# New queue orders in two FP4 feed-forward layers, their fill, and the attention norm between them

### Which function is being tuned?

```python
def fp4_quant_dequant(x):                 # blocks of 16 along the last dim
    xb = x.reshape(..., K // 16, 16)
    scale = maximum(max(abs(xb)) / 6.0, 1e-12)
    idx = searchsorted(_MID, abs(xb / scale))
    return _GRID[idx] * sign(xb) * scale

def _L0_ffn_ref(x, w_gate, w_up, w_down):  # inner width 352
    gate, y = fp4_linear(x, w_gate), fp4_linear(x, w_up)   # both operands quantized
    return fp4_linear(silu(gate) * y, w_down)

def _L0_attn_ref(x, ...):
    xn = rsqrt(sum(x * x) + EPS) * x * gamma * dim ** 0.5
    q, k, v, a, g = xn @ wq, xn @ wk, xn @ wv, xn @ wa, xn @ wg
    a = polar(sigmoid(abs(a)), angle(a))                   # complex
    y = associative_scan(lambda l, r: (r.a * l.a, r.a * l.kv + r.kv), (a, k * v))
    return (q * real(y) * silu(g)) @ wo

x = x + 0.5 * _L0_ffn_ref(_layernorm(x), ...)
x = x + _L0_attn_ref(_layernorm(x), ...)
x = x + 0.5 * _L0_ffn_ref(_layernorm(x), ...)
```

### Which lines change?

- POOL runs `value(d)` ahead of `fp4(d-1)` in each step of both layers. For that the negative scale gets three buffers by round, and DVE's wait for an earlier `fp4` moves from the first scale instruction to the second and becomes one round looser.
- ACT runs both silus of a step ahead of the square. PE runs the up-projection ahead of the transposes of a step.
- The fill of the first layer is reordered on all engines: DVE runs step 0 ahead of the rounding of the third batch and of the down weights; 36 idle transposes go ahead of PE's first work. In the second layer DVE's hidden product 0 and POOL's `value(0)` move ahead of the last chunk's norm.
- The attention's norm goes from DVE to ACT. The first four normed pairs use the free 256 columns of the narrow rounds' buffers and are transposed with those rounds; the first projection runs ahead of the transposes of rounds 6 and 7.

```diff
 # PE
             def ffn_step(f, s):
-                if f == 0 and s == PAIRS - 1:
-                    turn_a(0)
+                if s + 3 < PAIRS:
+                    up_mm(f, s + 3)
                 turn(f, s)
-                if f == 0 and s == PAIRS - 1:
-                    project(0)
                 if s + 3 < PAIRS:
                     gate_mm(f, s + 3, 1)
-                    up_mm(f, s + 3)
                 down_mm(f, s)
...
-            for s in range(PAIRS):
+            for s in range(PAIRS - 2):
                 ffn_step(0, s)
-            turn_a(1)
+            project(0)
+            turn(0, PAIRS - 2)
+            turn(0, PAIRS - 1)
+            down_mm(0, PAIRS - 2)
+            down_mm(0, PAIRS - 1)
             for i in range(1, PAIRS):
-                if i + 1 < PAIRS:
-                    turn_a(i + 1)
                 project(i)
+                if i + 3 < PAIRS:
+                    turn_a(i + 3)
 # ACT
+            def norm_a(i):
+                act.wait_ge(norm_ready, 2 * (CHUNKS + i + 1))
+                slot = q_slot(0, PAIRS - AHEAD + i)
+                for t in range(2):
+                    tile = 2 * i + t
+                    out = q_fp4[:, slot, t * D:(t + 1) * D] if i < AHEAD else a_norm[:, tile * D:(tile + 1) * D]
+                    nc.scalar.activation(out, x_tok[:, tile, :], ACT.Identity, scale=norm_scale[:, tile:tile + 1],
+                                         bias=norm_shift[:, tile:tile + 1]).then_inc(a_normed, 1)
...
             def ffn_step(f, s):
-                if f == 0 and s == PAIRS - 1:
-                    copy_a(0)
                 copy(f, s)
+                if f == 0 and s + AHEAD >= PAIRS:
+                    copy_a(s + AHEAD - PAIRS)
                 if s + 3 < PAIRS:
                     silu_gate(f, s + 3, 1)
+                if s + 4 < PAIRS:
+                    silu_gate(f, s + 4, 0)
+                if f == 0 and 0 <= s + AHEAD + 1 - PAIRS < AHEAD:
+                    norm_a(s + AHEAD + 1 - PAIRS)
                 if s + 2 < PAIRS:
                     square(f, s + 2)
-                norm_later(f, s + 4)
-                if s + 4 < PAIRS:
-                    silu_gate(f, s + 4, 0)
 # POOL
             def ffn_step(f, d):
+                if d < PAIRS:
+                    value(round_of(f, d), q_slot(f, d), *cols_of(d))
                 if 1 <= d <= PAIRS:
                     fp4(round_of(f, d - 1), q_slot(f, d - 1), *cols_of(d - 1))
                 if f == 0 and 4 <= d:
                     attn_norm_scale(d - 4)
-                if d < PAIRS:
-                    value(round_of(f, d), q_slot(f, d), *cols_of(d))
 # DVE, in scales()
-                wait(dve, q_fp4ed, q - 1)
                 nc.vector.tensor_scalar(q_inv[:, slot, a:b], q_amax[:, slot, a:b], 4 * SIXTH * TIE_DOWN,
                                         4 * SCALE_MIN * TIE_DOWN, ALU.mult, ALU.max).then_inc(q_scaled, 1)
-                nc.vector.tensor_scalar(q_nscale[:, slot, a:b], q_amax[:, slot, a:b], -4 * SIXTH, -4 * SCALE_MIN,
+                wait(dve, q_fp4ed, q - 2)
+                nc.vector.tensor_scalar(q_nscale[:, q % 3, a:b], q_amax[:, slot, a:b], -4 * SIXTH, -4 * SCALE_MIN,
                                         ALU.mult, ALU.min).then_inc(q_scaled, 1)
 # DVE, the fill and the first layer's rounds
             w_value()
-            for n in range(2, LOADS):
-                dve.wait_ge(x_in[n], 16)
-                chunk_stats(0, n)
+            ffn_step(0, 0)
+            batch_rounding(0, 2)
             w_add()
             w_subtract()
             w_fp4()
-            batch_scales(0, 2)
-
+            dve.wait_ge(x_in[3], 16)
+            chunk_stats(0, 3)
+            ffn_step(0, 1)
...
-            batch_rounding(0, 2)
-            for d in range(PAIRS):
+            for d in range(2, PAIRS + 1):
                 ffn_step(0, d)
-            norm_a(0)
-            norm_a(1)
-            ffn_step(0, PAIRS)
...
+            from_psum(0)
             ffn_step(0, PAIRS + 1)
```

More of the change, by code:

```diff
@@ L388, in project @@
                     mm = nc.tensor.matmul(psum[:, bank[slot], half * N:(half + 1) * N], proj_w[:, w, :],
-                                          a_T[:, slot, :], start=True, stop=True)
+                                          a_T[:, i % AHEAD, :], start=True, stop=True)
                 mm.then_inc(projected, 1)
@@ L412, in ffn_step, with turn_weights @@
                     gate_mm(f, s + 4, 0)
-            pe.wait_ge(ident_ready, 1)
-            pe.wait_ge(w_fp4ed, 1)
-            for m in range(2):
+            def turn_weights(m):
                 for c, (at, n) in enumerate(CH):
@@ L420, in _ @@
                 mm.then_inc(w_turned, 1)
+            pe.wait_ge(ident_ready, 1)
+            pe.wait_ge(w_valued, 1)
+            for n in range(36):
+                nc.tensor.transpose(psum[:, DN, 0:P], ident[:, :], ident[:, :])
+            pe.wait_ge(w_fp4ed, 1)
+            turn_weights(0)
             pe.wait_ge(h_pad, 1)
             turn_batch(0, 0)
+            turn_weights(1)
+            pe.wait_ge(w_ready, 1)
+            gate_mm(0, 0, 0)
             pe.wait_ge(w_ready, 2)
-            gate_mm(0, 0, 0)
-            gate_mm(0, 0, 1)
             up_mm(0, 0)
             turn_batch(0, 1)
-            turn_down_weights()
+            gate_mm(0, 0, 1)
             gate_mm(0, 1, 0)
@@ L573, in _ @@
             square_batch(0, 0)
-            turned_weights()
-            copy_batch(0, 0)
             square_batch(0, 1)
[L577 to L580, removed]
             norm_x(0, 2, 0, 0)
             norm_x(0, 3, 0, PD)
-            down_weights()
+            turned_weights(0)
+            copy_batch(0, 0)
+            turned_weights(1)
+            silu_gate(0, 0, 0)
+            copy_batch(0, 1)
+            silu_gate(0, 0, 1)
+            norm_later(0, 0)
+            silu_gate(0, 1, 0)
             square_batch(0, 2)
-            silu_gate(0, 1, 0)
+            square_weights(2, GU_COLS, W_COLS)
             silu_gate(0, 1, 1)
-            copy_batch(0, 2)
-            norm_later(0, 0)
             norm_later(0, 1)
             square(0, 0)
+            copy_batch(0, 2)
             silu_gate(0, 2, 0)
+            down_weights()
             silu_gate(0, 2, 1)
             norm_later(0, 2)
+            silu_gate(0, 3, 0)
             square(0, 1)
-            silu_gate(0, 3, 0)
             norm_later(0, 3)
-            for s in range(PAIRS):
+            for s in range(PAIRS - 2):
                 ffn_step(0, s)
+            norm_a(3)
+            copy(0, PAIRS - 2)
+            copy_a(2)
             take(0)
-            copy_a(1)
+            copy(0, PAIRS - 1)
+            copy_a(3)
+            norm_a(4)
+            norm_a(5)
             for i in range(1, PAIRS):
-                if i + 1 < PAIRS:
-                    copy_a(i + 1)
                 take(i)
+                if i + 3 < PAIRS:
+                    copy_a(i + 3)
+                if i + 5 < PAIRS:
+                    norm_a(i + 5)
             act.wait_ge(kv_ready, PAIRS)
@@ L740, in _, with products @@
                                     ).then_inc(gamma_ready, 1)
-            for c in range(2, CHUNKS):
-                layer_norm_scale(0, c)
+            layer_norm_scale(0, 2)
             value_batch(0, 2)
+            ffn_step(0, 0)
             fp4_batch(0, 2)
-            for d in range(PAIRS + 4):
+            layer_norm_scale(0, 3)
+            for d in range(1, PAIRS + 2):
                 ffn_step(0, d)
-            for i in range(PAIRS):
+            def products(i):
                 at, slot = slice(i * N, (i + 1) * N), i % 2
@@ L756, in _ @@
                                         ).then_inc(q_gate_ready, 1)
+            products(0)
+            ffn_step(0, PAIRS + 2)
+            ffn_step(0, PAIRS + 3)
+            for i in range(1, PAIRS):
+                products(i)
             def sine_kv(c):
@@ L781, in _ @@
             fp4_batch(1, 0)
+            value_batch(1, 1)
             layer_norm_scale(1, 2)
-            value_batch(1, 1)
+            fp4_batch(1, 1)
+            ffn_step(1, 0)
             layer_norm_scale(1, 3)
-            fp4_batch(1, 1)
-            for d in range(PAIRS + 1):
+            for d in range(1, PAIRS + 1):
                 ffn_step(1, d)
@@ L881, in ffn_step @@
                     attn_stats(d - 3)
+            def ffn_step(f, d):
+                if d < PAIRS:
+                    hidden(f, d)
+                after_hidden(f, d)
             def weights(n, a, b):
@@ L1076, in _ @@
             batch_rounding(1, 1)
+            hidden(1, 0)
             add_attn(3)
-            for d in range(PAIRS + 3):
+            after_hidden(1, 0)
+            for d in range(1, PAIRS + 3):
                 ffn_step(1, d)
```

96 lines of the change are left out of this document (50 added, 46 removed).

### Where does the old version spend its time?

How to read it: one execution, slowest core, us unless ns; L and a number is a source line. 1 busy time by engine, 2 the same in 40 slices (tenths; PEclk the granted TensorE clock), 3 DMA queues, 4 the chain that set the end, 5 groups by cost and what they waited for, 6 DMA issues and landing times.

```text
span 250.9 us, 2236 instructions
## 1 busy us (share of the span) xinstructions
PE 133.8 (53%) x601; PEld 97.9 (39%) x601; DVE 185.8 (74%) x386; ACT 101.8 (41%) x188; POOL 105.8 (42%) x134
## 2 busy tenths in 40 slices
PE   0056463666778469999100000331928866678654
PEld 0023132454566458888000000221604445456544
DVE  3867728799879964755629999999657889988630
ACT  2423333543133224465899852020433254433220
POOL 2508503555655553645300125265136444455520
PEclk9999675999979858999755555555865799999775
DMA  7500000000000000000000000000000000000010
GB/s 203 124 0 1 0 0 0 0 0 4 1 0 0 1 3 0 0 0 0 0 0 0 0 0 0 0 5 0 0 0 0 0 3 21 21 21 22 21 44 21
DMA packets 6220, 3.24 MB, mean 13 GB/s; under 512 B 512, under 2 KB 6208, under 8 KB 6208
## 3 DMA queue, kind: packets, MB, share of 16 engines
q1 hardware_dynamic: 5680, 2.74, 4.1%
q10 hardware_dynamic: 528, 0.36, 0.5%
HBM read 2.05 MB, written 1.05 MB: 12 GB/s over the span
## 4 chain that ended last, share of the span: by engine, by line
POOL 28%; DVE 23%; issue 23%; PE 16%; ACT 7%; DMA 1%; POOLq 1%; DVEq 0%
POOL q_val L687 11%; POOL q_fp L694 11%; PE psum L388 9%; POOL norm_scale L678 3%; PE psum L353 3%; DVE q_round L808 2%; DVE stats L799 2%; DVE tangent L1008 2%; DVE q_round L811 2%; ACT psum L509 2%; DMA x_tok<-in_L_attn_x_dram 1%; DVE recip L1033 1%; PE psum L317 1%; DVE psum L998 1%; DVE psum L1011 1%
## 5 line engine op out<-in xcount | busy, mean ns | idle before, releaser
L694 POOL TENSOR_TENSOR q_fp<-q_round,q_nscale 128x960 f32<-128x960 f32 (+3 forms) x21 | 30.1, 1432 | 55.7 <-DVE q_round L811 55.7
L509 ACT ACTIVATE psum<-q_val 128x960 int32<-128x960 f32 (+1 forms) x16 | 13.9, 867 | 58.0 <-POOL q_val L687 58.0
L687 POOL TENSOR_TENSOR q_val<-q_in,q_inv 128x960 f32<-128x960 f32 (+3 forms) x21 | 30.9, 1471 | 11.1 <-DVE q_inv L826 11.1
L353 PE MATMUL psum<-down_T,xh_T 128*128 128x128 f32 (+1 forms) x192 | 29.1, 310 | 9.6 <-ACT xh_T L521 9.6
L353 PEld LDWEIGHTS psum<-down_T,xh_T 128*128 128x128 f32 (+1 forms) x192 | 27.9, 221 | 13.8 <-ACT xh_T L521 11.7
L808 DVE SCALAR_TENSOR_TENSOR q_round<-psum,q_val 128x960 f32<-128x960 int32 (+3 forms) x21 | 19.2, 916 | 15.6 <-ACT psum L509 7.8
L397 PE MATMUL psum<-wo_sb,kv 128*128 128x128 f32 x32 | 7.1, 393 | 43.6 <-DVE kv L1046 43.6
L333 PE MATMUL psum<-gate_T,pre_T 128*128 128x352 f32 x32 | 18.0, 655 | 17.9 <-ACT silu L527 16.0
L805 DVE TENSOR_REDUCE q_amax<-q_in 128x60 f32<-128x960 f32 (+3 forms) x21 | 19.1, 910 | 8.3 <-ACT q_in L491 7.8
L397 PEld LDWEIGHTS psum<-wo_sb,kv 128*128 128x128 f32 x32 | 6.4, 295 | 44.5 <-issue 39.5
L388 PE MATMUL psum<-a_T,proj_w 128*128 128x256 f32 x96 | 22.5, 385 | 0.0
(11 more groups left out here) (106 smaller groups left out, 288.7 us busy)
## 6 DMA issues: line engine op xcount, KB each, us to landing
x_tok<-in_L_attn_x_dram SPq DMA_DIRECT2D x4, 256.0 KB, 4.3
out_dram<-x_tok SPq DMA_DIRECT2D x8, 128.0 KB, 1.8
w_raw<-in_L_ffn_w_down_dram ACTq DMA_DIRECT2D x1, 176.0 KB, 3.7
w_raw<-in_L_ffn_w_gate_dram ACTq DMA_DIRECT2D x1, 128.0 KB, 3.4
w_raw<-in_L_ffn_w_up_dram SPq DMA_DIRECT2D x1, 128.0 KB, 3.5
proj_raw<-in_L_attn_wa_dram SPq DMA_DIRECT2D x1, 128.0 KB, 3.2
proj_raw<-in_L_attn_wq_dram SPq DMA_DIRECT2D x1, 64.0 KB, 4.2
proj_raw<-in_L_attn_wk_dram SPq DMA_DIRECT2D x1, 64.0 KB, 4.0
```

Of the source, the lines that this page charges most:

```text
L353: mm = nc.tensor.matmul(psum[:, DN, t * D:(t + 1) * D], xh_T[0:n, s % 2, t, c, :], down_T[0:n, c, :], start=(c == 0), stop=(c == NCH - 1))
L509: nc.scalar.activation(sq_ps[:, lo:hi], q_val[:, q_slot(f, s), lo:hi], ACT.Square, scale=FOURTH_SCALE).then_inc(q_squared, 1)
L687: nc.gpsimd.tensor_tensor(blocks(q_val[:, slot, lo:hi]), blocks(q_in[:, slot, lo:hi]), spread(q_inv[:, slot, lo // BLOCK:hi // BLOCK], n), ...
L694: nc.gpsimd.tensor_tensor(blocks(q_fp4[:, slot, lo:hi]), blocks(q_round[:, slot, lo:hi]), spread(q_nscale[:, slot, lo // BLOCK:hi // BLOCK ...
```

### What were the times without the change?

| | us |
|---|---|
| time, median of 3 (range) | 252.39 (252.16 to 252.75) |
| the profiled execution's own time | 252.65 |
| its span | 250.9 |
| DVE busy | 185.8 (74%) |
| PE busy | 133.8 (53%) |
| POOL busy | 105.8 (42%) |
| ACT busy | 101.8 (41%) |
| share of POOL / DVE / PE / ACT in the chain that ended last | 28% / 23% / 16% / 7% |
| "issue" in that chain | 23% |

### What did the forecast say?

A ring through three engines, not any engine's load, bounds the FFN rounds; DVE bounds next. Gains of 10 (wide), 5 (narrow), 7 (fill), 3 (projection and norm) and 1 us (second layer's start) sum to 26: 226 us, range 217 to 237.

### What happened to the run time?

Change in run time: -16.0%.

| | before | after |
|---|---|---|
| time, median (range), us | 252.57 (252.16 to 253.79) | 211.93 (211.30 to 213.81) |
| ratio to before, 95% interval | | 0.8397 (0.8332 to 0.8461) |
| the profiled execution's own time | 252.65 | 212.49 |
| its span | 250.9 | 210.7 |

The kernel is 40.6 us faster. Medians are of all executions of a kernel, and the ratios leave out the few that ran in a slower state.

What follows compares the result with a forecast made beforehand.

Steps and rivals of the forecast that it cites:

- the fill: Start of the first layer: moving step 0 ahead removes a 6.41 us gap before the first product, gaining 7 us.
- the rounds: FFN rounds of both layers: wide steps gain 10 us and narrow ones 5 us, 15 us in all.
- the second fill: Start of the second layer's rounds: its earlier start gains 1 us.
- the hand-over to attention: First projection ahead of the last transposes, and the norm's move to ACT, save about 3 us on PE's path.
- The ring: FFN rounds: waits through POOL, ACT and DVE set the round, 3.47 of 7.1 us; product ahead of scaling opens it.
- The wide round: Wide FFN rounds: DVE bounds next, with 5.65 us of its own work a round, against 7.1 us before.
- The wide steps: Wide rounds of both layers: seven steps gain 1.4 us each, making 10 us.
- The narrow steps: Narrow rounds: first layer's at 6.0 us, not 6.65; second layer's gain about 0.8 us each; together 5 us.
- The held scale instruction: DVE's small scale instruction in a wide round: of its 1.43 us, about 1.25 is being held until POOL's product ends.
- The rival: FFN rounds: later transposes let silus starve DVE by 1.36 us in 16 rounds, time 267 us; slower given 0.05.

### Why the forecast of 226 us was wrong in size

The measured time is 211.9 us, from 252.6. The main cause is one swap on POOL: with the product of a round ahead of the scaling of the round before it, and nothing else moved, the old kernel took 229.0 us, 22.7 of the 40.6 us. With everything of the change but that swap it took 239.2 us, 12 to 13 us less than before. The rest, some 5 us, comes only when both are there: with the old order on POOL the new fill puts the first two products 12.2 us apart, where the new kernel has 8.0. By term of the forecast, measured less predicted: the fill 7.5 us, the rounds 5.2, the second fill 3.1, the hand-over to attention less by 1.6; together 14.2 us.

- **The ring.** The forecast said that no engine's load but a ring through POOL, ACT and DVE sets the rounds, and that the swap opens it. Right: the 3.47 us that POOL waited for each steady wide rounding fell to 0.4 to 1.1 us in the first layer, and came back to the same 3.47 when the swap was undone.
- **The wide round.** It was put at 5.65 us, DVE's own work in it. Measured between the first layer's products 1 to 4: 5.5, 5.0 and 5.5. Right, a little high. DVE is in use for 5.40 of 5.50, 4.90 of 5.00 and 5.40 of 5.50 us there, which fits the forecast that it bounds these rounds. It is not shown that it does so alone: the chain of waits runs through PE for about 60% of the stretch from 31 to 50 us, and PE is in use for 4.5 of 5.0 us in the second of these rounds.
- **The sum of the rounds: a term that was too small.** 15 us were forecast for both layers, 20.2 were measured (9.1, 10.1, and 1.0 behind the last product). The wide steps (from product 0 to 4 of each layer) made the difference: the forecast counted seven at the steady gain of 1.4 us, 10 us, and the eight that there are gained 14.7. Of that, 4.4 us came at the first step of the second layer (8.2 us before, 3.8 after), where no earlier round has to be scaled and rounded; with the swap alone the first steps of the two layers fell from 7.1 and 8.2 us to 2.7 and 4.2. In the first layer the new fill takes this back, since it puts DVE's other work there: 8.0 us after, 7.1 before. The six other wide steps gained 1.9 us each on average. The narrow steps came out as forecast in sum (some 5 us): those of the first layer took 5.5 us instead of the 6.0 forecast, and those of the second gained less than 0.8 each.
- **The fill: the step that failed most.** Its gain was read off one gap in the chain of waits, 6.41 us, and put at 7. It was 14.5 at the first product and 13.6 at the second. The chain shows only the wait that came last at each point. DVE's idle time up to product 1 shows what there was to win: 13.4 of 40.8 us before, 1.3 of 27.2 after, which is 12.1 of the 13.6 us by which product 1 comes earlier. Order did this: with all of the change but the swap on POOL the first product still came at 24.4 us (23.7 with it, 38.1 before), while the 36 idle transposes of this fill, alone in the old kernel, brought 0.3 us of the whole time. One step of the order was undone by itself: with DVE's first step put back behind work that round 0 doesn't need, the kernel took 217.7 us, 5.8 more, and POOL ran nothing for 9.6 us. Which parts of the reordering bring the rest of the 14.5 us was not measured.
- **The second fill.** Forecast 1 us; from the end of the projections to the second layer's first product 4.1 us were gained, and putting its order on DVE and POOL back costs about 5.9 us of the whole time, by the ratios to the old kernel (0.8629 against 0.8397), known to some 3 us.
- **The hand-over to attention.** Forecast 3 us, measured 1.4 from the last product to the end of the projections. Both parts matter, however: the first projection put back behind the last transposes on all engines costs 4.6 us (216.6 us; in the profiled execution 3.3 of it in this stretch), the norm put back on DVE 5.6 us (217.5 us). Part of the difference is where the stretch begins: product 7 now stands ahead of the scaling of round 6, so two scalings lie behind it (at 65.97 and 68.91 us) where one did (91.67), and the last comes 4.9 us behind it instead of 4.1. The last down product still waits for the sum of the one before, 0.61 us.
- **The held scale instruction.** The forecast read its 1.43 us as 1.25 us of waiting for POOL, whose product ended at 208.46 where it ended at 208.52. Right: it takes 0.19 us now, at most 0.42, and up to 1.72 again with the old order on POOL. Over the kernel the group fell from 12.8 to 4.3 us busy. The Trainium skill, "SBUF — State Buffer", section "Who interferes with whom", says that VectorE and GpSimd share one pair of SBUF ports, that a `tensor_scalar` can take it in a two-port mode, and that the one that comes second waits for the whole instruction; the traces agree with that, as the 1.43 us began 0.45 us behind POOL's product and ended 0.06 behind it.
- **The rival** of the forecast was that the transposes, now behind a product, make the silus late, and these starve DVE by 1.36 us in each of 16 rounds. DVE did wait 1.94 us for a silu at one step (product 2 to 3 of the second layer, 7.0 us in the profiled execution). But there PE was in use throughout at a granted clock of 0.71, and a version with the same instructions up to that step took 5.0 us at 1.00: the low clock is what made that silu late. The orders on ACT and PE that might guard against the rival, silus ahead of the square and up-projection ahead of the transposes, are worth 1 us or nothing: put back one at a time, the kernel took 213.0 and 212.9 us.
- **PE's clock** was not in the forecast. It is not the main cause: the 36 idle transposes at the start, alone in the old kernel, changed 252.2 us to 251.8. In the new kernel they are worth 3.4 us (215.4 without them); 1.9 us of that stand in the fill, where the first hidden product does wait for PE.

Open remains how the 18 us beside the swap divide among the fill, the hand-over and the second fill: undone one at a time, the parts cost more in sum (5.8, 3.4, 4.6, 5.6 and 5.9 us) than they can have brought together.

### What carries over to other kernels?

Where several engines pass rounds on to each other, look for an instruction that feeds the ring (here the product) queued behind one that only ends an earlier round (the scaling): swapping the two opens the wait between them until the next engine bounds. Here a wait of 3.47 us in a round of 7.1 became a round of 5.0 to 5.5 us, and the gain was larger at a first round, where no earlier one stands in between. Size what reordering a fill can bring by the idle time of the engine that will bound it, not by the gap in the chain of waits. And when an instruction moves in one queue, move what follows it in all queues: one projection moved on PE alone cost 10.8 us, moved on all engines 4.6.

### What did the runs show of the hardware?

- PE's granted clock can differ where the work before it is the same. Behind the last product of the second layer PE ran 18 matmuls in 4.7 to 4.9 us, in the new kernel (busy for 2.48 us) and in a version with idle transposes ahead of the second layer (2.84 us), and 28 in both in the 5 us ahead of these, at 1.00; in the next 5 us the clock stood at 1.00 in the first and at 0.50 in the second, where the same down product took 2.93 us instead of 1.60. What decides between them was not found.
- In the middle of attention, from 110 to 130 us, PE runs no matmul and its clock is 0.50; in the twelve microseconds from 150 on, with PE in use for 10.69 of 12.20 us, it is 0.83 on average, and 1.00 in the 3.9 us behind them. The Trainium skill, "TensorE: Matmul & The Clock Gate", section "What's actually happening", says that the throttled state is the default and activity releases it; the trace agrees with that in this stretch.
- Other DVE instructions than the scales take longer beside POOL. The second rounding step of the down weights, of the same size on the same engine, took 0.52 us in the old kernel and 1.26 in the new, where POOL's scaling ran from 25.43 to 26.77:

```profile
24.84 0.52 DVE L811 SCALAR_TENSOR_TENSOR w_round<-w_sq,w_round 128x352 f32<-128x352 bf16 x1
```

```profile
25.43 1.34 POOL L728 TENSOR_TENSOR q_fp<-q_round,q_nscale 128x512 f32<-128x512 f32 x1
...
25.88 1.26 DVE L858 SCALAR_TENSOR_TENSOR w_round<-w_sq,w_round 128x352 f32<-128x352 bf16 x1
```

It reads both inputs from SBUF. The roundings of the rounds, which read one input from PSUM, took no longer: 1.16 us at 38.06 beside a POOL product that ran from 37.10 to 38.92, and 1.16 at 210.70 in the kernel before, with POOL idle.
